# In-lists from compacted runs of records, and gathered rows normalized on GpSimd

**Trace summary.** The page is one execution under the profiler, slowest core; times in us unless marked ns, Lnnn a source line. Parts: engine busy times, 40 slices in busy tenths (PEclk is TensorE's granted clock), DMA queues, the critical chain, the costliest instruction groups (busy, mean ns, idle before and its releaser), DMA issues. The chain is left out here.

```text
span 3673.5 us, 93376 instructions
## 1 busy us (share of the span) xinstructions
PE 2948.5 (80%) x19557; PEld 1889.6 (51%) x19557; DVE 3293.7 (90%) x13569; ACT 2409.8 (66%) x5752; POOL 2186.8 (60%) x2359
## 2 busy tenths in 40 slices
PE   0355458888888888888886699999999999999998
PEld 0122136666666666666664355555555555555554
DVE  8866569999999999999996799999999999999998
ACT  2000059999999899999996366666666666666665
POOL 0377635554555455455553677777777777777774
PEclk8665579999999999999998799999999999999999
DMA  1000047776666676676664577777776777777775
GB/s 53 1 1 1 7 71 129 131 133 126 134 130 130 124 134 130 124 131 133 133 132 107 135 184 182 182 183 180 182 181 181 181 182 182 183 182 182 181 183 134
DMA packets 626187, 493.55 MB, mean 134 GB/s; under 512 B 330800, under 2 KB 599600, under 8 KB 625680
## 3 DMA queue, kind: packets, MB, share of 16 engines
q1 hardware_dynamic: 568016, 386.66, 42.1%
q0 software_dynamic: 57792, 102.97, 17.3%
HBM read 331.99 MB, written 157.29 MB: 133 GB/s over the span
## 5 line engine op out<-in xcount | busy, mean ns | idle before, releaser
L2569 POOL DMA_INDIRECT s_rows<-h_dram,s_idx x1044 | 992.4, 951 | 292.6 <-issue 242.5
L2161 POOL TENSOR_TENSOR m_q_rows<-m_x1s,m_h1s 128x384 f32<-128x384 f32 x261 | 260.6, 999 | 604.9 <-ACT m_h1s L2219 543.6
L2689 PE MATMUL sp_g<-s_wb,s_hT 128*128 128x512 f16 x2349 | 609.1, 379 | 0.0
L2702 PE MATMUL sp_g<-s_proj,s_onehot 128*128 128x384 f16 x3132 | 594.1, 326 | 0.0
L2153 POOL DMA_INDIRECT m_xg<-in_x_dram,m_idx x522 | 498.1, 954 | 153.3 <-issue 99.7
L2605 ACT ACTIVATE s_proj<-sp_p,s_share 128x384 f16<-128x384 f32 (+1 forms) x522 | 298.0, 571 | 230.6 <-PE sp_p L2677 229.7
L2677 PE MATMUL sp_p<-s_wq,s_dT 128*128 128x384 f16 x1566 | 344.3, 329 | 95.4 <-DVE s_proj L2813 94.3
L2702 PEld LDWEIGHTS sp_g<-s_proj,s_onehot 128*128 128x128 f16 x3132 | 306.3, 98 | 172.0
L2616 ACT ACTIVATE s_ru<-sp_g,s_unscale 128x768 f32<-128x768 f32 x261 | 235.0, 901 | 190.0 <-PE sp_g L2702 190.0
L729 POOL DMA_INDIRECT lists_src<-p_ent,p_pos x240 | 233.6, 974 | 185.2 <-issue 181.2
L2183 ACT ACTIVATE m_h<-m_x,m_nm,m_rs 128x128 f32<-128x128 f32 x783 | 325.7, 479 | 0.2 <-DVE m_nm L2350 0.2
(11 more groups left out here) (282 smaller groups left out, 7807.9 us busy)
## 6 DMA issues: line engine op xcount, KB each, us to landing
m_x<-in_x_dram SPq DMA_DIRECT2D x261, 192.0 KB
h_dram<-m_h1s SPq DMA_DIRECT2D x261, 192.0 KB
q_dram<-m_q_rows SPq DMA_DIRECT2D x261, 192.0 KB
s_h_rows<-h_dram SPq DMA_DIRECT2D x261, 192.0 KB
s_q_rows<-q_dram SPq DMA_DIRECT2D x261, 192.0 KB
out_dram<-s_out_rows SPq DMA_DIRECT2D x261, 192.0 KB
s_erow<-lists_dst SPq DMA_DIRECT2D x261, 128.0 KB
s_erow<-lists_src SPq DMA_DIRECT2D x261, 128.0 KB
```

The source lines that it names most:

```text
L2161: G_.tensor_tensor(q_rows[:, st.slot(4), :], x1s[:, st.slot(4), :], h1s[:, st.slot(4), :], ALU.add).then_inc(S["q"], 1)
L2569: G_.indirect_dma_start(out=rows[:, s4, q, :], out_offset=None, in_=h1_dram[0:G * GROUP, :], in_offset=bass.IndirectOffsetOnAxis(ap=idx[:, ...
L2689: T.matmul(bank[:, t, :], hT[:, st.slot(4), of, t * P:(t + 1) * P], wb[:, w, :], start=(q == 0), stop=False, skip_group_check=True)
L2702: mm = T.matmul(ps_g[s2][:, t, 0:H3], onehot[:, st.slot(4), k, t * P:(t + 1) * P], proj[:, s2, k, w, :], start=False, stop=(k == 1 and w = ...
```

**Starting point.**

| what | value |
|---|---|
| device time, median of 3 | 3710.95 us (3706.43 to 3711.96) |
| span of the profiled execution | 3673.5 us |
| TensorE busy | 2948.5 us (80%) |
| VectorE busy | 3293.7 us (90%) |
| ScalarE busy | 2409.8 us (66%) |
| GpSimd busy | 2186.8 us (60%) |
| DMA, mean over the span | 134 GB/s |

**Task.**

```python
h = relu(layernorm(x))                                  # layer 0: messages and maximum
feat = concat([h[dst], h[src] - h[dst]], -1)
m = relu(feat @ W1 + b1) @ W2 + b2
x = x + segment_max(m, dst)

h = relu(layernorm(x))                                  # layer 1: one GRU step
a_in  = segment_mean((h @ W_in.T  + b_in)[src],  dst)
a_out = segment_mean((h @ W_out.T + b_out)[dst], src)
x = x + gru_cell(concat([a_in, a_out], 1), h, w_ih, w_hh, b_ih, b_hh)
```

**Change tried.** The first stage now compacts, with the out-edges, also `src`, `dst` and three facts about each kept edge (how many edges its node has, whether it is the node's last edge, whether it is the first) to the left of each partition's row, and writes records of five words to `in_runs` (512 to a partition) and the first-edge flags to `in_past`. A group's kept edges lie in at most two partitions' runs, so the second stage fetches two windows of 128 records, whose starts (`run_at`) SyncE loads from SBUF, and joins them by a bitwise or. The comparisons and the matmuls that sorted are gone; the resets of the running maximum come from one matmul with the flags. The two tiles of gathered rows are normalized on GpSimd. One in-list of five words a record goes out in place of a list and its row numbers, and the third stage takes the share 1/degree of the in-list from it and counts the degrees of the out-list alone.

```diff
 # prepare_sorted, vector (new)
+link(V.tensor_tensor_scan(out=nth[:, :], data0=same[:, 0:WIDTH], data1=ones_c[:, :], initial=0.0, op0=ALU.mult, op1=ALU.add))
+link(V.tensor_tensor(nth_last[:, :], nth[:, :], same[:, 1:WIDTH + 1], ALU.mult))
+link(V.tensor_tensor(nth_last[:, :], nth[:, :], nth_last[:, :], ALU.subtract))
+link(V.tensor_tensor_scan(out=length[:, ::-1], data0=same[:, WIDTH:0:-1], data1=nth_last[:, ::-1], initial=0.0,
+                          op0=ALU.mult, op1=ALU.add))
...
+link(V.scalar_tensor_tensor(out=runs[:, :, 2], in0=to_i[:, 0:RUN], scalar=1.0, in1=kept_run[:, :], op0=ALU.add, op1=ALU.mult))
+link(V.tensor_tensor(runs[:, :, 3], runs[:, :, 2], run_last[:, :], ALU.mult))
+link(V.tensor_tensor(runs[:, :, 4], run_share[:, :], kept_run[:, :], ALU.mult))
+V.tensor_tensor(pasts[:, :], run_past[:, :], kept_run[:, :], ALU.mult).then_inc(s_runs, 1)
 # layer_max_sorted, sync
 def edges_in(st):
-    e0 = sp.value_load(first_edge[0:1, bass.ds(st.t, 1)], min_val=0, max_val=P * COLS - SPREAD * P)
+    after(sp, "lst", st, back=4)
+    sp.sem_inc(S["go"], 1)
     after(sp, "sorted", st, back=4)
-    sp.dma_start(win[:, st.slot(UN), :, :].rearrange("p c f -> p (c f)"),
-                 edges_dram[bass.ds(e0, SPREAD * P), :].rearrange("(p c) f -> p (c f)", c=SPREAD)).then_inc(d_win[st.slot(4)], 16)
+    for k in range(2):
+        r0 = sp.value_load(run_at[0:1, k, bass.ds(st.t, 1)], min_val=0, max_val=(P + 2) * RUN - P)
+        sp.dma_start(win[:, st.slot(UN), k, :], in_runs[bass.ds(r0, P), :]).then_inc(d_win[st.slot(4)], 16)
+        sp.dma_start(starts[k:k + 1, st.slot(UN), :], in_past[bass.ds(r0, P)].rearrange("(o s) -> o s", o=1)).then_inc(d_win[st.slot(4)], 16)
 def list_out(st):
-    after(sp, "idx", st, per=2)
+    after(sp, "idx", st)
     sp.sem_inc(S["go"], 1)
-    landed(sp, d_lst, st, back=2, per=32)
-    sp.dma_start(lists[0][bass.ds(st.t * P, P), :], lst[:, st.slot(UN), :]).then_inc(d_lst[st.slot(2)], 16)
-    sp.dma_start(rows_dram[0][bass.ds(st.t * P, P), :], idx[:, st.slot(4), :]).then_inc(d_lst[st.slot(2)], 16)
+    landed(sp, d_lst, st, back=2)
+    sp.dma_start(in_lists[bass.ds(st.t * P, P), :], lst[:, st.slot(UN), :]).then_inc(d_lst[st.slot(2)], 16)
 # gpsimd (new; gather now waits for "lst" and for "hg", back=4)
+def gathered_rows(st):
+    after(pool, "rs", st, per=2)
+    after(pool, "tn", st, back=2)
+    pool.sem_inc(S["go"], 1)
+    for q in range(3, 5):
+        G_.tensor_scalar(h[:, st.slot(2), q, :], xg[:, st.slot(4), q - 3, :], rs[:, st.slot(4), q:q + 1], nm[:, st.slot(4), q:q + 1],
+                         ALU.mult, ALU.add).then_inc(S["hg"], 1)
-fixed_loop(pool, G, [(6, gather), (13, carried)], SPAN)
+fixed_loop(pool, G, [(6, gather), (8, gathered_rows), (13, carried)], SPAN)
 # scalar: the loop of normalize over 5 tiles becomes one over 3; the copy of lst is gone
-    A.copy(lst[:, st.slot(UN), :], ps_k[:, 0:4]).then_inc(S["srt"], 1)
 # tensor: eight matmuls of sort become one
+def run_starts(st):
+    landed(pe, d_win, st, per=64)
+    after(pe, "srt", st, back=1)
+    T.matmul(ps_k[:, 0:P], no_more[:, :], starts[:, st.slot(UN), :], start=True, stop=True).then_inc(S["sorted"], 1)
 # vector
-for c in range(SPREAD):
-    V.tensor_scalar(oneh[:, st.slot(2), c, :], iota_slot[:, :], first_rank[:, bass.ds(st.t, 1)], win[:, st.slot(UN), c, 0:1],
-                    ALU.add, ALU.is_equal).then_inc(S["oneh"], 1)
+def joined(st):
+    landed(v, d_win, st, per=64)
+    landed(v, d_gat, st, back=UN, per=32)
+    landed(v, d_lst, st, back=UN)
+    V.tensor_tensor(lst[:, st.slot(UN), :], win[:, st.slot(UN), 0, :], win[:, st.slot(UN), 1, :], ALU.bitwise_or).then_inc(S["lst"], 1)
+def places(st):
+    after(v, "lst", st)
+    at = lst[:, st.slot(UN), 2:4].bitcast(F32)
+    V.tensor_scalar(at, at, base_f[:, bass.ds(st.t, 1)], None, ALU.add).then_inc(S["idx"], 1)
 # layer_gru_sparse, sync: five transfers in place of six (one 128 KB broadcast less)
 # layer_gru_sparse, vector
-for k in range(2):
-    V.tensor_scalar(junk[:, k, :], erow[:, st.slot(4), k, :, 2], ent[:, st.slot(UN), k, 2:3], 0.0, ALU.is_equal, ALU.add,
-                    accum_out=cnt[:, s2, k:k + 1]).then_inc(S["cnt"], 1)
+V.tensor_scalar(junk[:, :], erow[:, st.slot(4), :, 2], ent[:, st.slot(UN), 2:3], 0.0, ALU.is_equal, ALU.add,
+                accum_out=cnt[:, s2, :]).then_inc(S["cnt"], 1)
```

More of the change, by code:

```diff
@@ L18 @@
 EPS = 1e-5
+HALO = 136
+RUN = 512
+FIELDS = 5
+WIDE = 64.0
 F32 = mybir.dt.float32
@@ L579, in prepare_sorted @@
     MAX_TRIPS = COLS // (RING * PART)
-    APART = 65536.0
     FAR = 1.0e6
     KEY_BITS = int(n_nodes).bit_length()
-    assert KEY_BITS + int(COLS).bit_length() <= 31
+    KEY = (1 << KEY_BITS) - 1
+    WIDTH = COLS + 2 * HALO
+    assert KEY_BITS + int(COLS).bit_length() <= 31 and KEY_BITS + 2 + int(WIDTH).bit_length() <= 31
+    assert COLS >= GROUP + P and RUN >= 4 * P and RUN <= COLS
     SPAN = 4
@@ L598, in prepare_sorted @@
         planes = [sb(f"planes{q}", [P, 2, COLS], I32) for q in range(2)]
+        wide_i = sb("wide_i", [P, WIDTH], I32)
+        wide = sb("wide", [P, WIDTH])
+        same = sb("same", [P, WIDTH + 1])
+        nth = sb("nth", [P, WIDTH])
+        nth_last = sb("nth_last", [P, WIDTH])
+        length = sb("length", [P, WIDTH])
         shift_i = sb("shift_i", [P, COLS], I32)
-        high_i = sb("high_i", [P, COLS], I32)
-        low_i = sb("low_i", [P, COLS], I32)
-        loc_1 = sb("loc_1", [P, COLS])
         last = sb("last", [P, COLS])
         past = sb("past", [P, COLS])
-        near_i = sb("near_i", [P, 3, COLS], I32)
-        near = sb("near", [P, 3, COLS])
+        bits_i = sb("bits_i", [P, COLS], I32)
         sf = sb("sf", [P, COLS])
-        df = sb("df", [P, COLS])
         flag = sb("flag", [P, COLS])
@@ L622, in prepare_sorted @@
         over = sb("over", [P, COLS])
-        edge = sb("edge", [P, COLS, 4])
+        kept_run = sb("kept_run", [P, RUN])
+        run_bits = sb("run_bits", [P, RUN], I32)
+        run_last = sb("run_last", [P, RUN], I32)
+        run_past = sb("run_past", [P, RUN], I32)
+        run_len = sb("run_len", [P, RUN], I32)
+        run_wide = sb("run_wide", [P, RUN])
+        run_share = sb("run_share", [P, RUN])
+        runs = sb("runs", [P, RUN, FIELDS])
+        pasts = sb("pasts", [P, RUN], BF16)
+        no_runs = sb("no_runs", [2, RUN * FIELDS], I32)
+        no_pasts = sb("no_pasts", [2, RUN], BF16)
+        tri_f = sb("tri_f", [P, P])
+        start = sb("start", [P, 2])
+        before_g = sb("before_g", [P, 3, G])
+        at_f = sb("at_f", [P, 3, G])
         entries = sb("entries", [P, COLS, 4], F16)
@@ L659, in prepare_sorted @@
         in_ps = ps("in")
+        at_ps = [ps(f"at{k}") for k in range(3)]
         s_load, s_tmp, s_const, s_v, s_red, s_sum = (sem(q) for q in ("loaded", "pool_constants", "constants", "vector", "row_sums", "sums"))
-        s_kept, s_kmax, s_trips, s_fill, s_edges, s_span, s_in = (sem(q) for q in ("kept", "kept_max", "trips", "cleared", "edges_ready", "spans", "in_counts"))
+        s_kept, s_kmax, s_trips, s_fill, s_runs, s_span, s_in = (sem(q) for q in ("kept", "kept_max", "trips", "cleared", "runs_ready", "spans", "in_counts"))
+        s_start, s_before, s_at = (sem(q) for q in ("row_starts", "rows_before", "rows_found"))
         s_zero, s_oh, s_rank, s_read, s_last, s_pos, s_chain = (sem(q) for q in ("sums_cleared", "onehot", "ranks", "read", "sums_final", "positions", "columns"))
-        s_field, s_blank = sem("fields"), sem("records_blank")
         s_scat = [sem(f"scattered{h}") for h in range(RING)]
@@ L675, in _ @@
             sp.dma_start(planes[0][:, 0, :], rows(src)).then_inc(s_load, 16)
[L676 to L679, removed]
+            sp.dma_start(planes[0][:, 1, :], rows(dst[HALO:HALO + P * COLS])).then_inc(s_load, 16)
+            sp.dma_start(wide_i[:, 0:COLS], rows(dst[0:P * COLS])).then_inc(s_load, 16)
+            sp.dma_start(wide_i[:, COLS:WIDTH], rows(dst[COLS:(P + 1) * COLS])[:, 0:2 * HALO]).then_inc(s_load, 16)
+            sp.wait_ge(s_tmp, 3)
             sp.dma_start(lists[1][0:G * P, :].rearrange("(p g) e -> p g e", p=P), blank[:, :, :]).then_inc(s_fill, 16)
-            sp.wait_ge(s_edges, 5)
-            sp.dma_start(edges_dram.rearrange("(p c) f -> p c f", p=P), edge[:, :, :]).then_inc(s_out, 16)
+            sp.dma_start(in_runs[P * RUN:(P + 2) * RUN, :].rearrange("(p c) f -> p (c f)", p=2), no_runs[:, :]).then_inc(s_out, 16)
+            sp.dma_start(in_past[P * RUN:(P + 2) * RUN].rearrange("(p c) -> p c", p=2), no_pasts[:, :]).then_inc(s_out, 16)
             sp.wait_ge(s_trips, 1)
             trips = sp.value_load(kept_i[0:1, 1:2], min_val=1, max_val=MAX_TRIPS)
+            sp.wait_ge(s_runs, 1)
+            sp.dma_start(in_runs[0:P * RUN, :].rearrange("(p c) f -> p (c f)", p=P),
+                         runs[:, :, :].rearrange("p c f -> p (c f)").bitcast(I32)).then_inc(s_out, 16)
```

(136 more changed lines are left out.)

122 lines of the change are left out of this document (69 added, 53 removed).

**After the run.** New time over old: 1.041, so slower.

The changed kernel took 3860.27 us (median of 4, 3854.04 to 3862.22) against 3708.69 us for the kernel before: a ratio of 1.041, 95% interval 1.0395 to 1.0425, slower by 151.6 us. In a later set of runs on other chips the kernel before took 3676 us and the changed kernel, again as it is, 3859.80 us (ratio 1.0496, interval 1.0478 to 1.0514). The span of the profiled execution of the kernel before, 3673.5 us, fits the latter time, so the differences of the two traces add up to some 185 us and not to 152.

What follows compares the result with a forecast made beforehand. The prediction took SyncE's queue to bound the message stage after the change: +167 us there, -45 us in the third stage and +18 us of preparation sum to +140 us, giving 3850 us, range 3600 to 3990.

Steps and rivals of the forecast that it cites:

- VectorE and ScalarE lose about a microsecond a tile: Message stage: comparisons leave VectorE (1.04 us a tile), normalizations leave ScalarE (0.87 us); neither holds it near 5.7 us.
- SyncE's queue was nearly full: Message stage: SyncE's tile takes 5.37 us before; with two loads and eight issues it needs 6.2 to 7.2 us.
- The point taken for the tile: Message stage: 6.35 us a tile, 0.64 us over 5.71, times 261 tiles, is +167 us.
- one load and two issues: SyncE's queue, message stage: added cost a tile, 2 x 0.52 us for issues plus about 0.8 us for the second load.
- The third stage gives back 45 us: Third stage: one of two degree counts and a broadcast transfer go; at most 6% of some 1600 us, counted -45 us.
- The first stage grows by 18 us: Preparation: two scans over 1264 columns and 13 operations on the runs add +18 us.
- The sum, +140 us: Whole kernel: the message, third-stage and preparation terms together, giving 3850 us; slower by over 0.2% had chance 0.63.
- The way to the other side: Message stage: SyncE's loads overlap issues, the tile falls to about 4.9 us, 3480 us; faster by over 0.2% 0.33.

**Why the prediction was right.**

The main cause of the outcome: in the message stage SyncE's stream of loads and issues became the longest of all streams and paces every tile. With the change, SyncE loads two numbers from SBUF and issues eight transfers for a tile, against one and six before; its own waits for other engines fell from 0.88 us a tile to 0.10 us (in the 1300 us from 520 us on, from 160.1 us to 0.3 us), and the stage grew from 1533.4 to 1754.9 us. The kernel before, given one more load and two more small issues a tile and nothing else of the change, took 3941.46 us against 3676.47 us. The changed kernel took 3570.23 us with one load taken out, and 3511.10 us with the two fetches of flags taken out, against 3859.80 us. All three runs change SyncE's stream and leave the engines' work nearly as it was.

Step by step, where SyncE's own time is the time of a tile less SyncE's waits in it:

- VectorE and ScalarE lose about a microsecond a tile and no longer hold the stage: right. VectorE went from 5.52 to 4.63 us a tile (386.58 us in 70 tiles, 277.65 us in 60), ScalarE from 5.34 to 4.51 us. Nothing of that came back as time, because neither was the longest stream after the change.
- SyncE's queue was nearly full and would need 6.2 to 7.2 us a tile: right. It had 0.88 us of waits a tile; 5.87 - 0.88 = 4.99 us were its own. After the change its own time is 6.72 - 0.10 = 6.62 us.
- The point taken for the tile, 6.35 us against 5.71 us, worth +167 us: too low. The stage lost 221.5 us, 0.85 us a tile. What the change adds was not put too low: one load and two issues were to cost 0.8 + 2 x 0.52 = 1.84 us, and SyncE's own time rose by 6.62 - 4.99 = 1.63 us. The mis-sized term is the own time to which they were added: 6.35 - 1.84 = 4.51 us, from one tile of 5.37 us less most of a microsecond of waiting, where the whole stage has 4.99 us. The two errors partly cancel.
- The prices found by taking things out, 1.11 us a tile for a load and 0.67 us for a flag issue, would make 1.11 + 2 x 0.67 = 2.45 us and so do not add up to that 1.63 us. The traces show two reasons. Without the flag fetches the loads that stay are shorter, 0.28 us against 0.47 us. And the kernel before has longer issues: summed over 400 us of the stage, its six take 2.63 us a tile and the changed kernel's eight 2.79 us.
- The third stage gives back 45 us: near, 52.2 us. TensorE's wait for VectorE's scaled projection, 23.2 us in 400 us before, is 4.3 us after, and TensorE is busy 388.95 of 400 us.
- The first stage grows by 18 us: right, 15.8 us; the two scans over 1264 columns take 2.78 and 2.79 us of it.
- The sum, +140 us, was forecast against 3710.95 us and gave 3850 us; measured were 151.6 us on that chip. On other chips, where the kernel before takes 3676 us, the change costs 184 us, and the stages' differences in the traces give 185.2 us. So part of the closeness of 3850 us is luck: against the kernel before as it ran on the other chips, +140 us is 44 us short.
- The way to the other side, the loads overlapping with the issues so that the tile falls to 4.9 us and the time to 3480 us, did not happen. The gaps ahead of the two windows' fetches stand in the queue at 1.33 and 1.01 us, and the load itself is recorded in SyncE's own stream at 0.47 us in the median.

The normalization on GpSimd, the other suspect, is not the cause: with it back on ScalarE and the rest of the change in place the kernel took 3858.13 us. Whether it pays once the queue is short wasn't tried. Nor are late windows the cause: after the first 30 us of the changed kernel's message stage no engine is recorded waiting for them.

The Trainium skill says under "DMA: Bandwidth & Descriptors", section "Issuing engines are not separate DMA queues", that starting DMAs from several engines saves only the time in which the sequencer initiates them, which is "usually small relative to the DMA itself". This trace agrees for one transfer, 0.35 us of issue against 2.5 us until the rows of x land. But the issues of a tile stand one behind the other, and leaving out two fetches of 256 bytes was worth 348.7 us.

The Trainium skill's "Perfetto Trace Analysis", section on what "DMA-bound" means, describes a bound by the issuing sequencer as a track that is solid DMA slices. This case's trace differs: the DMA slices are 2.65 us of a tile of 6.36 us, and the rest are gaps in which loads and register operations stand. So the sign to look for was the absence of waits.

**What to carry to other kernels.**

Count the instructions of the engine that issues the transfers as a stream of its own: issues, loads of numbers and address arithmetic per tile, and how much of its period it spends waiting. A change that relieves two compute engines at the price of two small fetches and a load turns into a loss when that stream had only 0.88 us of room in a 5.9 us tile. When no engine is near full and the DMA engines are at 0.41, look for the stream that never waits; the test is to give the old kernel the new stream alone. Whether moving the small fetches to another engine's queue turns this change into a gain was not tried.

**What the runs showed of the hardware.**

- A SyncE issue takes much the same time in the median whatever its size: in the changed kernel 0.29 us recorded for 256 bytes and 0.33 to 0.36 us for 2.5 KB and for 192 KB. Leaving the small ones out was worth 0.67 us of a tile each, the shorter loads included. Single issues stand longer, in the kernel before up to 2.41 us, and what held them was not tried:

```profile
L2113 SPq DMA_DIRECT2D m_x<-in_x_dram x70: 6/355/2409, 1004.9 to 1399.8; - x70
```

- A load from SBUF took longer in the changed kernel, 0.47 us in the median and up to 1.04 us, than in the kernel before, where the trace has:

```profile
L2106 SPq TENSOR_LOAD <-first_edge x70: 263/293/587, 1002.9 to 1398.1; - x70
```

  Two loads a tile in place of one is not why: with both loads kept and the flag fetches left out it took 0.28 us in the median, and with one load and the flag fetches kept 0.68 us. So the longer loads come with the small fetches; by which way was not tried.
- TensorE's granted clock in the 400 us from 1000 us fell from a mean of 0.99 to 0.91 (a mix of its 2.4 and 1.2 GHz levels) while TensorE's busy time there fell from 330.86 to 309.48 us, and it was 0.99 again in the two runs that took both loads or two issues out of SyncE's stream. It is not what set the time: another execution of the changed kernel had 0.94 in the same stretch and took 3859.43 us against 3860.46 us.
